# A two-layer graph kernel: GpSimd takes one of four layer-norm tiles, and four groups of values are prepared ahead of the first attention weights

## The chip, the cores and the metric

The kernel runs on one core of a Trainium2 chip. The metric is the time of one execution on the device in microseconds; lower is better. The core has TensorE (PE in the profile), VectorE (DVE), ScalarE (ACT), GpSimd (POOL) and SyncE (SP), each with a queue of its own that runs in order, and 16 DMA engines that move data between DRAM and SBUF. Engines wait for one another by semaphores. All queues, waits and buffers of this kernel are written out by hand.

## What is computed

Two graph attention layers over 8192 nodes with 128 features, each behind a layer norm and with a residual.

```python
h = maximum(layernorm(x), 0)
# layer 0
wh = h @ W
wh1 = wh @ a[:128];  wh2 = wh @ a[128:]
e = wh1 + wh2.T;  e = where(e > 0, e, 0.2 * e);  e = where(adj > 0, e, -9e15)
x = x + elu(softmax(e, axis=-1) @ wh)
# layer 1
h = maximum(layernorm(x), 0)
Qn = cos_normalize(h @ Wq.T);  Kn = cos_normalize(h @ Wk.T)
att = softmax(where(adj > 0, Kn @ Qn.T, -9e15), axis=1)
x = x + 0.5 * (att @ h) + 0.5 * h
```

`adj` is 8192 x 8192 int32, and each layer reads it whole.

## The kernel before

The 8192 nodes are 64 tiles of 128 nodes (`T = 64`), each a square of 128x128 float32. Four tiles are a group (`TG = 16` groups).

**Prologue.** x is loaded into `xs` (its memory is `q_buf` in the profile). VectorE takes the statistics of each tile (`bn_stats`, L638), works out scale and bias for 16 tiles at a time (`variance`, `scale_bias`, L603 to L617), and normalises each tile into one half of a ring of two groups (`norm1`, L626; the ring `h_ring` is part of `hl_buf` in the profile). TensorE transposes the four tiles of a group (`t1`, L925), ScalarE copies them out with the relu and sums them (`copy_h1t`, L359, with an accumulator read), TensorE multiplies them with the extended weights (`project`, L939), and ScalarE evicts the result to `v_buf` in two halves (`evac1`, L366). A half of the ring is free for group g once the transposes of group g - 2 are done (`s_h1t`). VectorE's loop is: normalise group g + 2, statistics of group g + 7, and at every fourth group the scales of the next 16 tiles. The last five groups have no statistics left beside them. ScalarE and TensorE each handle the groups in order; ScalarE loads the table of Exp (L387) behind the copy of group 14.

Then comes a row of small steps. VectorE finds the maxima of the logits' two parts over the nodes of each partition (L671 to L676), GpSimd takes the maximum over partitions (`partition_all_reduce`, L347), and VectorE and ScalarE form the factors: `f_col` for the values, `th_col` and `row_word` for the weights. SyncE writes the row words to DRAM (L270) and loads them back spread over all partitions, as `r_ring` (L276).

GpSimd's queue in the prologue is short: it builds the identity (L340, L342), fills two constants (L344, L345), and does the all-reduce. In the program the operations of L342 and L347 each have one instruction ahead of them that loads the engine code they need; in the profile it shows as two of MODIFY_POOL_CONFIG.

**Layer 0.** Eight chunks (`NC0`) of 1024 target nodes. In each, 32 units (`U0`): a unit is two tiles of source nodes, its adjacency (1 MB) lands in one of 8 slots of `ring`, ScalarE turns it into signs (L471), VectorE makes the weights with two SCALAR_TENSOR_TENSOR of 1024 elements (L788; the first waits for the signs, and in a chunk's first unit for `r_ring`), and TensorE does 48 matmuls of 128x129 (L993). SyncE refills a slot once TensorE has used it. "Mask u" and "sign u" below are L788 and L471 of unit u.

The values that TensorE multiplies with must be scaled and split in two float16 parts. This is done in 16 groups of four tiles (`ZT = 4`): `value_scaled` on VectorE (L714) writes a ring of two groups `vz_ring`, `value_high` on ScalarE (L401) writes the high part, `value_low` on VectorE (L720) the low part. Group q is needed at unit 2q. Groups 0 and 1 are prepared ahead of mask 0; the others stand between the masks of chunk 0, a scaling behind mask 2q - 4 and a low part behind mask 2q - 3. On ScalarE the high parts 0 and 1, the preset of the other set of sums (L408) and the signs follow each other. From chunk 1 on, parts of the epilogue of the chunk before (L731, L736, L740, L743, L749 and others) stand between the masks of a chunk.

**Layer 1.** Q and K are projected and normalised, and 16 blocks of 512 target nodes run over all sources: scores (L1059), exponential (L535), mask (L846), split (L541, L851) and values (L1076).

Of the kernel before, what the change touches and what calls it, by code (L numbers as in the profile page):

```python
# [53 lines left out]
ZT = 4  # L54
UNIT = 64.0
# [7 lines left out]
def graph_layers(nc, x, adj, w, wt, a, wqk, out):  # L63
    ctx = ExitStack()
    with ctx:
# [49 lines left out]
        vz_ring = scratch[:, 2 * C0:2 * C0 + 2 * ZT * (D + 1)].rearrange("p (r t c) -> p r t c", r=2, t=ZT)  # L115
# [27 lines left out]
        s_h1 = sem("h1_ready")  # L143
        s_h1t = sem("h1t_ready")
# [193 lines left out]
        @block.gpsimd  # L338
        def _(pool):
            nc.gpsimd.memset(ident[:, :], 0.0).then_inc(s_ident, 1)  # L340
            pool.wait_ge(s_ident, 1)
            nc.gpsimd.affine_select(out=ident[:, :], in_=ident[:, :], compare_op=ALU.not_equal, fill=1.0,  # L342
                                    base=0, pattern=[[-1, P]], channel_multiplier=1).then_inc(s_ident, 1)
            nc.gpsimd.memset(empty_w[:, :], EMPTY).then_inc(s_const, 1)  # L344
            nc.gpsimd.memset(u_buf[:, :, D:D + 2], 1.0).then_inc(s_const, 1)  # L345
            pool.wait_ge(s_ab, 5)
            nc.gpsimd.partition_all_reduce(ab_top[:, :], ab_max[:, :], P, bass.bass_isa.ReduceOp.max).then_inc(s_top, 1)  # L347
# [3 lines left out]
        def _(act):  # L351
# [47 lines left out]
            def value_high(q):  # L399
                act.wait_ge(s_vz, q + 1)  # L400
                nc.scalar.activation(v2_tiles[:, ZT * q:ZT * q + ZT, 0:D + 1], vz_ring[:, q % 2, :, :],  # L401
# [53 lines left out]
            def chunk(c, par):  # L455
                first = isinstance(c, int) and c == 0

                if first:
                    parts = {2 * q - 3: (lambda q=q: value_high(q)) for q in range(2, T // ZT)}
                    value_high(0)  # L460
                    value_high(1)
# [133 lines left out]
        def _(dve):  # L595
# [25 lines left out]
            def norm1(g):  # L621
                if g >= 2:
                    dve.wait_ge(s_h1t, g - 1)
                for k in range(4):
# [85 lines left out]
            def value_scaled(q):  # L710
                if q >= 2:
                    dve.wait_ge(s_vl, q - 1)
                f4 = f_col[:, ZT * q:ZT * q + ZT].unsqueeze(2).to_broadcast([P, ZT, D + 1])
                V.tensor_tensor(vz_ring[:, q % 2, :, :], v0[:, ZT * q:ZT * q + ZT, 0:D + 1], f4,  # L714
                                ALU.mult).then_inc(s_vz, 1)

            def value_low(q):
                dve.wait_ge(s_vh, q + 1)
                tiles = v2_tiles[:, ZT * q:ZT * q + ZT, :]
                V.tensor_tensor(tiles[:, :, VW:VW + D + 1], vz_ring[:, q % 2, :, :], tiles[:, :, 0:D + 1],  # L720
# [47 lines left out]
            def chunk(c, par):  # L768
                first = isinstance(c, int) and c == 0
                if first:  # L770
                    parts = {2 * q - 4: (lambda q=q: value_scaled(q)) for q in range(2, T // ZT)}
                    parts |= {2 * q - 3: (lambda q=q: value_low(q)) for q in range(2, T // ZT)}
                    value_scaled(0)
                    value_scaled(1)
                    value_low(0)
                    value_low(1)
# [138 lines left out]
        def _(pe):  # L915
# [12 lines left out]
            def t1(g, r, start=False):  # L928
                pe.wait_ge(s_h1, g + 1)
                if not start:  # L930
# [206 lines left out]
```

## Time and profile before

| | |
|---|---|
| median of 3 runs | 2218.35 us (2218.17 to 2219.93) |
| the profiled execution, by the clock outside | 2218.35 us |
| its span in the profile | 2216.6 us |
| TensorE busy | 2164.0 us, 98% |
| VectorE busy | 1978.9 us, 89% |
| ScalarE busy | 1641.7 us, 74% |
| GpSimd busy | 1.4 us |

Engines' times are busy times, and matmuls are pipelined with modelled ends, so a busy TensorE can still wait a little between matmuls; their count in a stretch tells more. The time in square brackets behind a row is how long the engine was idle before it, and what released it. Units of layer 0 are at 57.7 us (unit 0) to about 141.7 us (unit 28), and chunk 1 begins with unit 32.

### The profile page before, as it was taken

To read this page: it belongs to the slowest core of one execution; us is meant where nothing else is said; L and a number is where in the kernel's file an instruction comes from. 1 tells how busy PE (TensorE), PEld (TensorE's weight loads), DVE (VectorE), ACT (ScalarE), POOL (GpSimd) and SP (SyncE) were. 2 spreads that over 40 slices of the span, in tenths; PEclk is the share of its full clock that TensorE was granted. 3 is DMA by queue.
4 is the path that set the end of the run, shared out by engine and by line. 5 is a ranking of instruction groups with operands and counts; after the bars stand their busy time and mean duration, and the time that the engine had idled before them with its cause. 6 is when DMAs were issued, how large, how long until landed. Compare 5 with 4: busy or idle time off the path is not lost.

```text
span 2216.6 us, 66895 instructions
## 1 busy us (share of the span) xinstructions
PE 2164.0 (98%) x28181; PEld 1781.4 (80%) x28181; DVE 1978.9 (89%) x1685; ACT 1641.7 (74%) x1446; POOL 1.4 (0%) x9
## 2 busy tenths in 40 slices
PE   5999999999999979999999999999999999999998
PEld 4999999999999966777777777777777777777776
DVE  7999999999999799888888888888888888888887
ACT  5777778878788667777777777777777777777776
POOL 0000000000000000000000000000000000000000
PEclk9999999999999999999999999999999999999999
DMA  6899999999999824565565665665665555656653
GB/s 251 308 367 396 392 401 398 400 404 396 397 404 388 351 76 162 191 217 195 208 219 191 215 212 195 218 206 202 210 200 214 205 202 211 211 203 205 219 194 114
DMA packets 153490, 573.37 MB, mean 259 GB/s; under 512 B 9888, under 2 KB 10336, under 8 KB 152928
## 3 DMA queue, kind: packets, MB, share of 16 engines
q1 hardware_dynamic: 144096, 549.78, 67.8%
q10 hardware_dynamic: 9216, 20.98, 2.4%
q8 instruction: 140, 2.29, 0.4%
q14 instruction: 38, 0.31, 0.0%
HBM read 558.11 MB, written 12.62 MB: 257 GB/s over the span
## 4 chain that ended last, share of the span: by engine, by line
PE 88%; DVE 7%; issue 4%; ACT 1%; DMA 0%; DVEq 0%; POOL 0%; ACTq 0%; POOLq 0%
PE bank L1076 31%; PE bank L1059 30%; PE bank L993 26%; DVE ring L788 4%; DVE hl_buf L813 1%; DVE hl_buf L714 0%; DVE norm L802 0%; DVE v_buf L820 0%; DVE q_buf L820 0%; PE bank L1020 0%; ACT hl_buf L419 0%; ACT ring L535 0%; DMA r_ring<-a_rows 0%; DVE stats L749 0%; DVE norm L810 0%
## 5 line engine op out<-in xcount | busy, mean ns | idle before, releaser
L535 ACT ACTIVATE ring<-bank 128x1024 f32<-128x1024 f32 x512 | 523.7, 1023 | 358.5 <-PE bank L1059 358.3
L1076 PEld LDWEIGHTS bank<-u_buf,hl_buf 128*128 128x128 f16 x12288 | 721.5, 97 | 60.1 <-DVE hl_buf L851 0.3
L846 DVE SCALAR_TENSOR_TENSOR ring<-ring 128x2048 f32<-128x2048 int32 x256 | 586.8, 2292 | 176.5 <-ACT ring L535 176.5
L1076 PE MATMUL bank<-u_buf,hl_buf 128*128 (+2 forms) x12288 | 742.3, 220 | 0.2 <-DVE hl_buf L851 0.2
L993 PE MATMUL bank<-v_buf,ring 128*128 128x129 f16 (+1 forms) x12288 | 713.1, 220 | 8.3 <-DVE ring L788 7.7
L993 PEld LDWEIGHTS bank<-v_buf,ring 128*128 128x128 f16 x12288 | 708.2, 98 | 13.3 <-issue 12.4
L1059 PE MATMUL bank<-v_buf,q_buf 128*128 128x512 f16 x3072 | 704.9, 379 | 2.3 <-ACT ring L535 1.3
L788 DVE SCALAR_TENSOR_TENSOR ring<-r_ring,th_word,ring 128x1024 f32<-128x1024 f32 x512 | 620.8, 1283 | 25.2 <-ACT ring L471 22.3
L851 DVE TENSOR_TENSOR hl_buf<-ring,hl_buf 128x2048 f16<-128x2048 f32 x256 | 584.8, 2285 | 0.0
L471 ACT ACTIVATE ring<-ring 128x2048 f32<-128x2048 int32 x256 | 481.1, 1907 | 94.1 <-DMA ring<-adj 90.5
L1059 PEld LDWEIGHTS bank<-v_buf,q_buf 128*128 (+1 forms) x3072 | 290.0, 98 | 305.4 <-issue 2.5
L541 ACT ACTIVATE hl_buf<-ring 128x2048 f16<-128x2048 f32 x256 | 487.1, 1903 | 0.6 <-DVE ring L846 0.6
L1020 PE MATMUL bank<-wqk_sb,hl_buf 128*128 128x256 f32 x128 | 33.2, 405 | 12.1 <-DVE hl_buf L813 11.7
L1020 PEld LDWEIGHTS bank<-wqk_sb,hl_buf 128*128 128x128 f32 x128 | 23.9, 197 | 18.3 <-ACT hl_buf L477 7.4
L445 ACT ACTIVATE hl_buf<-q_buf,nbias,rstd 128x128 f32<-128x128 f32 x64 | 25.8, 483 | 8.5 <-DVE nbias L617 8.5
L925 PE MATMUL bank<-ident,hl_buf 128*128 128x128 f32 x128 | 20.6, 289 | 9.7 <-DVE hl_buf L626 9.6
L401 ACT ACTIVATE v_buf<-hl_buf 128x516 f16<-128x516 f32 x16 | 10.2, 641 | 25.9 <-DVE hl_buf L714 25.9
L419 ACT ACTIVATE hl_buf<-bank,den 128x128 f32<-128x128 f32 x64 | 17.3, 381 | 12.7 <-DVE den L731 12.7
L925 PEld LDWEIGHTS bank<-ident,hl_buf 128*128 128x128 f32 x128 | 15.6, 148 | 13.5 <-DVE hl_buf L626 8.2
L550 ACT ACTIVATE r_ring<-bank,den 128x128 f32<-128x128 f32 x64 | 18.1, 371 | 6.7 <-DVE den L868 6.7
L1031 PE MATMUL bank<-ident,hl_buf 128*128 128x128 f32 x128 | 17.3, 278 | 4.1 <-DVE v_buf L820 4.0
L491 ACT ACTIVATE hl_buf<-bank 128x1024 f32<-128x1024 f32 x16 | 16.4, 1024 | 6.5 <-PE bank L1020 6.5
(102 smaller groups left out, 399.0 us busy)
## 6 DMA issues: line engine op xcount, KB each, us to landing
ring<-adj SPq DMA_DIRECT2D x512, 1024.0 KB, 5.4
r_ring<-a_rows SPq DMA_DIRECT2D x8, 512.0 KB, 7.3
x_dram<-q_buf ACTq DMA_DIRECT2D x8, 512.0 KB, 7.4
h_dram<-hl_buf ACTq DMA_DIRECT2D x8, 512.0 KB, 7.3
hl_buf<-h_dram SPq DMA_DIRECT2D x16, 256.0 KB, 2.7
r_ring<-x_dram ACTq DMA_DIRECT2D x16, 256.0 KB, 3.9
r_ring<-h_dram ACTq DMA_DIRECT2D x16, 256.0 KB, 4.1
out<-r_ring ACTq DMA_DIRECT2D x16, 256.0 KB, 3.9
```

Source lines behind the costliest of these rows:

```text
L445: ins = nc.scalar.activation(h_buf[:, it * P:(it + 1) * P], xs[:, bass.ds(c * C0 + it * P, P)], ACT.Relu, bias=nbias[:, it:it + 1], scale= ...
L471: nc.scalar.activation(slot(k), slot(k, I32), ACT.Sign).then_inc(s_sg, 1)
L535: nc.scalar.activation(p_ring[:, k, hf * 1024:(hf + 1) * 1024], bank[:, 2 * hf:2 * hf + 2, :].rearrange("p b n -> p (b n)"), ACT.Exp, scal ...
L541: nc.scalar.activation(hl_buf[:, 0, k, :], p_ring[:, k, :], ACT.Copy).then_inc(s_ph, 1)
L788: ins = V.scalar_tensor_tensor(half, r_ring[:, par, :].rearrange("p (b n) -> p b n", b=2), th_word[:, 2 * u + jj:2 * u + jj + 1], half, AL ...
L846: V.scalar_tensor_tensor(p_ring[:, k, :], adj_ring[:, k, :], 0.0, p_ring[:, k, :], ALU.is_gt, ALU.mult).then_inc(s_m, 1)
L851: V.tensor_tensor(hl_buf[:, 1, k, :], p_ring[:, k, :], hl_buf[:, 0, k, :], ALU.subtract).then_inc(s_pl, 1)
L925: ins = nc.tensor.transpose(dst[:, f], src[:, f], ident[:, :])
L993: ins = mm(acc0(par, it), weights0(k, ps)[:, it // 4, jj, f], v2[:, bass.ds((2 * j + us) * VW, D + 1)], start=False, stop=False, skip_grou ...
L1020: ins = mm(qk_banks(r)[:, k * 2 * D:(k + 1) * 2 * D], ht_ring[:, r, k * P:(k + 1) * P], wqk_sb[:, :], start=True, stop=True)
L1059: ins = mm(bank[:, 2 * hf + m, :], q_buf[:, qs, bass.ds(j * P, P)], k_buf[:, ks, bass.ds(i * IW, IW)], start=(x == 0), stop=(x == 2))
L1076: ins = mm(o, hl_buf[:, ps, k, f], v.rearrange("p o c -> p (o c)"), start=head and m == 0 and it % 2 == 0 and (ps, us) == (0, 0), stop=tai ...
```

## The change

It has two parts, which touch different steps of the prologue.

First, of each group's four tiles VectorE normalises three, and GpSimd the fourth, into the same place of the ring and from the same scales. It waits for the scales of the 16 tiles and for the transposes that free the half of the ring; its own semaphore `s_h1p` is one more thing that TensorE waits for ahead of each group's transposes. Second, `vz_ring` holds four groups (`ZR = 4`), four groups of values are prepared ahead of mask 0, and the other twelve stand between the masks with a scaling behind mask 2(q - 4) and a low part behind the mask after it.

```diff
+ZR = 4
...
-        vz_ring = scratch[:, 2 * C0:2 * C0 + 2 * ZT * (D + 1)].rearrange("p (r t c) -> p r t c", r=2, t=ZT)
+        vz_ring = scratch[:, 2 * C0:2 * C0 + ZR * ZT * (D + 1)].rearrange("p (r t c) -> p r t c", r=ZR, t=ZT)
...
+        s_h1p = sem("h1_last_tile_ready")
...
             nc.gpsimd.memset(u_buf[:, :, D:D + 2], 1.0).then_inc(s_const, 1)
+            for g in range(TG):
+                pool.wait_ge(s_stat, len(LN) * (g // 4 + 1))
+                if g >= 2:
+                    pool.wait_ge(s_h1t, g - 1)
+                t = 4 * g + 3
+                nc.gpsimd.tensor_scalar(h_ring[:, g % 2, 3 * P:4 * P], xs[:, t * P:(t + 1) * P],
+                                        rstd[:, t:t + 1], nbias[:, t:t + 1], ALU.mult, ALU.add).then_inc(s_h1p, 1)
             pool.wait_ge(s_ab, 5)
...
                 if first:
-                    parts = {2 * q - 3: (lambda q=q: value_high(q)) for q in range(2, T // ZT)}
-                    value_high(0)
-                    value_high(1)
+                    parts = {2 * (q - ZR) + 1: (lambda q=q: value_high(q)) for q in range(ZR, T // ZT)}
+                    for q in range(ZR):
+                        value_high(q)
                     act.wait_ge(s_vsum, 2)
                     preset(1)
...
-                for k in range(4):
+                for k in range(3):
...
             def value_scaled(q):
-                if q >= 2:
-                    dve.wait_ge(s_vl, q - 1)
+                if q >= ZR:
+                    dve.wait_ge(s_vl, q - ZR + 1)
...
-                    parts = {2 * q - 4: (lambda q=q: value_scaled(q)) for q in range(2, T // ZT)}
-                    parts |= {2 * q - 3: (lambda q=q: value_low(q)) for q in range(2, T // ZT)}
+                    parts = {2 * (q - ZR): (lambda q=q: value_scaled(q)) for q in range(ZR, T // ZT)}
+                    parts |= {2 * (q - ZR) + 1: (lambda q=q: value_low(q)) for q in range(ZR, T // ZT)}
                     value_scaled(0)
-                    value_scaled(1)
-                    value_low(0)
-                    value_low(1)
+                    for q in range(1, ZR):
+                        value_scaled(q)
+                        value_low(q - 1)
+                    value_low(ZR - 1)
...
             def t1(g, r, start=False):
                 pe.wait_ge(s_h1, g + 1)
+                pe.wait_ge(s_h1p, g + 1)
```

On VectorE's queue, ahead of mask 0 and just behind it, the rows were these (hl_buf<-v_buf,f_col is a scaling, v_buf<-hl_buf,v_buf a low part, ring<-r_ring,th_word,ring half a mask):

```order
L714 TENSOR_TENSOR hl_buf<-v_buf,f_col 128x516 [waits factors_ready,words_step]
L714 TENSOR_TENSOR hl_buf<-v_buf,f_col 128x516
L720 TENSOR_TENSOR v_buf<-hl_buf,v_buf 128x4x129 [waits values_high] x2
L788 SCALAR_TENSOR_TENSOR ring<-r_ring,th_word,ring 128x2x512 [waits r_in0,mask_ready]
L788 SCALAR_TENSOR_TENSOR ring<-r_ring,th_word,ring 128x2x512
L714 TENSOR_TENSOR hl_buf<-v_buf,f_col 128x516 [waits values_low]
```

and in the changed kernel they are these:

```order
L723 TENSOR_TENSOR hl_buf<-v_buf,f_col 128x516 [waits factors_ready,words_step]
L723 TENSOR_TENSOR hl_buf<-v_buf,f_col 128x516
L729 TENSOR_TENSOR v_buf<-hl_buf,v_buf 128x4x129 [waits values_high]
L723 TENSOR_TENSOR hl_buf<-v_buf,f_col 128x516
L729 TENSOR_TENSOR v_buf<-hl_buf,v_buf 128x4x129 [waits values_high]
L723 TENSOR_TENSOR hl_buf<-v_buf,f_col 128x516
L729 TENSOR_TENSOR v_buf<-hl_buf,v_buf 128x4x129 [waits values_high] x2
L798 SCALAR_TENSOR_TENSOR ring<-r_ring,th_word,ring 128x2x512 [waits r_in0,mask_ready]
L798 SCALAR_TENSOR_TENSOR ring<-r_ring,th_word,ring 128x2x512
L723 TENSOR_TENSOR hl_buf<-v_buf,f_col 128x516 [waits values_low]
```

Two scalings and two low parts have moved ahead of mask 0; the scaling behind mask 0 is that of group 4, not of group 2.

On ScalarE's queue at the same place there stood, before (v_buf<-hl_buf is a high part, bank<-v_sum the preset, ring<-ring a sign):

```order
L401 ACTIVATE v_buf<-hl_buf 128x4x129 [waits values_scaled] x2
L408 ACTIVATE bank<-v_sum 128x387 [waits v_sum_ready]
L408 ACTIVATE bank<-v_sum 128x387
L408 ACTIVATE bank<-v_sum 128x258
L471 ACTIVATE ring<-ring 128x2048 [waits adj_in0]
```

The changed kernel has four of the first row there (as its L410) in place of two, and the preset and the signs behind them.

GpSimd's queue, from the identity to the all-reduce, is in the changed kernel (ISA is the load of engine code; ab_top<-ab_max is the all-reduce):

```order
L344 AFFINE_SELECT ident<-ident 128x128
L346 MEMSET empty_w 128x128
L347 MEMSET u_buf 128x64x2
L353 TENSOR_SCALAR hl_buf<-q_buf,rstd,nbias 128x128 [waits ln1_step] x2
L353 TENSOR_SCALAR hl_buf<-q_buf,rstd,nbias 128x128 [waits h1t_ready,ln1_step] x14
L356 ISA
L356 ISA ab_top<-ab_max 128x3 [waits ab_step]
```

The 16 tiles stand between the last memset and the load of code that belongs to the all-reduce; before the change that load followed the memset.

## Rows read from the trace of the kernel before

**Rows 1.** The page: busy time of each engine, and the chain by engine.

```profile
PE 2164.0 (98%) x28181; PEld 1781.4 (80%) x28181; DVE 1978.9 (89%) x1685; ACT 1641.7 (74%) x1446; POOL 1.4 (0%) x9
...
PE 88%; DVE 7%; issue 4%; ACT 1%; DMA 0%; DVEq 0%; POOL 0%; ACTq 0%; POOLq 0%
```

**Rows 2.** Waits, 0 to 62 us: who for whom, us, times, longest.

```profile
PE bank L993 <- DVE ring L788: 7.0, 1, 7.0
...
DVE ring L788 <- DMA r_ring<-a_rows: 2.7, 1, 2.7
```

**Rows 3.** Timeline of VectorE, 20.6 to 24.5 us: start, duration, line, count.

```profile
21.43 1.10 DVE L626 TENSOR_SCALAR hl_buf<-q_buf,rstd,nbias 128x128 f32<-128x128 f32 x4
...
23.22 1.10 DVE L626 TENSOR_SCALAR hl_buf<-q_buf,rstd,nbias 128x128 f32<-128x128 f32 x4
```

**Rows 4.** Timeline of all engines, 25 to 41 us, the last groups.

```profile
35.84 0.66 PE L925 MATMUL bank<-ident,hl_buf 128*128 128x128 f32 x4 [1.30 <-DVE hl_buf L626]
...
36.20 4.33 DVE L626 TENSOR_SCALAR hl_buf<-q_buf,rstd,nbias 128x128 f32<-128x128 f32 x16
...
38.18 0.61 ACT L359 ACTIVATE hl_buf<-bank 128x512 f32<-128x512 f32 x1
...
38.77 0.60 PE L925 MATMUL bank<-ident,hl_buf 128*128 128x128 f32 x4
...
39.52 0.61 ACT L359 ACTIVATE hl_buf<-bank 128x512 f32<-128x512 f32 x1
```

**Rows 5.** Timeline of GpSimd, 0.5 to 48 us.

```profile
10.09 0.28 POOL L342 TENSOR_SCALAR_AFFINE_SELECT ident<-ident 128x128 f32<-128x128 f32 x1 [9.16 <-issue]
...
10.48 0.20 POOL L345 MEMSET u_buf<- 128x128 f16 x1
47.05 0.39 POOL L347 PARTITION_ALL_REDUCE ab_top<-ab_max  x1 [36.36 <-DVE ab_max L676]
```

**Rows 6.** Instructions of L342, then L347: durations in ns, first and last start.

```profile
L342 POOLq MODIFY_POOL_CONFIG  x2: 11/11/11, 1.1 to 1.2; - x2
...
L347 POOLq MODIFY_POOL_CONFIG  x2: 1/1/1, 10.9 to 10.9; - x2
```

**Rows 7.** Timeline of all engines, 49 to 56 us, up to mask 0.

```profile
49.71 1.30 DVE L714 TENSOR_TENSOR hl_buf<-v_buf,f_col 128x516 f32<-128x516 f32 x2
50.44 1.24 ACT L401 ACTIVATE v_buf<-hl_buf 128x516 f16<-128x516 f32 x2 [1.26 <-DVE hl_buf L714]
51.11 1.30 DVE L720 TENSOR_TENSOR v_buf<-hl_buf,v_buf 128x516 f16<-128x516 f32 x2
...
51.59 1.20 ACT L408 ACTIVATE bank<-v_sum 128x387 f32<-128x387 f32 x3
52.72 3.69 ACT L471 ACTIVATE ring<-ring 128x2048 f32<-128x2048 int32 x2
55.12 1.28 DVE L788 SCALAR_TENSOR_TENSOR ring<-r_ring,th_word,ring 128x1024 f32<-128x1024 f32 x1 [2.70 <-DMA r_ring<-a_rows]
```

**Rows 8.** TensorE by stretch: length, busy and matmuls, granted clock, DMA share, GB/s.

```profile
57.70:62.80 5.10, 5.05 (x48) 0.51 0.01 3
...
87.70:141.70 54.00, 53.64 (x866) 1.00 0.95 357
141.70:183.00 41.30, 41.29 (x720) 1.00 1.01 381
...
183.00:211.80 28.80, 28.04 (x484) 1.00 1.02 406
```

**Rows 9.** Timelines: VectorE from 139 us, its L736, and TensorE from 140 us.

```profile
139.05 19.26 DVE L788 SCALAR_TENSOR_TENSOR ring<-r_ring,th_word,ring 128x1024 f32<-128x1024 f32 x16
...
168.77 0.69 DVE L736 TENSOR_SCALAR hl_buf<-hl_buf 128x1024 f32<-128x1024 f32 x1
...
186.53 22.28 PE L993 MATMUL bank<-v_buf,ring 128*128 x384 [0.59 <-DVE ring L788]
208.97 6.23 PE L993 MATMUL bank<-v_buf,ring 128*128 x104 [0.17 <-DVE ring L788]
```

More of the change, by code:

```diff
@@ L400, in value_high @@
                 act.wait_ge(s_vz, q + 1)
-                nc.scalar.activation(v2_tiles[:, ZT * q:ZT * q + ZT, 0:D + 1], vz_ring[:, q % 2, :, :],
+                nc.scalar.activation(v2_tiles[:, ZT * q:ZT * q + ZT, 0:D + 1], vz_ring[:, q % ZR, :, :],
                                      ACT.Copy).then_inc(s_vh, 1)
@@ L710, in value_scaled @@
             def value_scaled(q):
-                if q >= 2:
-                    dve.wait_ge(s_vl, q - 1)
+                if q >= ZR:
+                    dve.wait_ge(s_vl, q - ZR + 1)
                 f4 = f_col[:, ZT * q:ZT * q + ZT].unsqueeze(2).to_broadcast([P, ZT, D + 1])
-                V.tensor_tensor(vz_ring[:, q % 2, :, :], v0[:, ZT * q:ZT * q + ZT, 0:D + 1], f4,
+                V.tensor_tensor(vz_ring[:, q % ZR, :, :], v0[:, ZT * q:ZT * q + ZT, 0:D + 1], f4,
                                 ALU.mult).then_inc(s_vz, 1)
@@ L719, in value_low @@
                 tiles = v2_tiles[:, ZT * q:ZT * q + ZT, :]
-                V.tensor_tensor(tiles[:, :, VW:VW + D + 1], vz_ring[:, q % 2, :, :], tiles[:, :, 0:D + 1],
+                V.tensor_tensor(tiles[:, :, VW:VW + D + 1], vz_ring[:, q % ZR, :, :], tiles[:, :, 0:D + 1],
                                 ALU.subtract).then_inc(s_vl, 1)
```

## The prediction

> **What bounds the kernel now.** I read the page's busy line and its chain first [rows 1]. The reader is to see that TensorE is busy for 98% of the span and that the chain of work that ended last is 88% TensorE, on three lines of matmuls that this change does not touch. So the edits can only act in front of those matmuls: on the moment at which the first matmul on weights (L993) starts, and on the holes between L993's matmuls in the first two chunks. The prologue is the first 57.7 us, 2.6% of the span; nobody should expect much of it.
>
> The waits of the first 62 us come next [rows 2]. TensorE waits 7.0 us for VectorE's first masked weights (L788), and VectorE waits 2.7 us of that for the row factors that a DMA spreads over all partitions. GpSimd sits idle 36.4 us ahead of its all-reduce, until the maxima are there [rows 5]. So there is one line of dependence: layer norm, transposes, projection, then ab_max, GpSimd's all-reduce, the row words, their trip through DRAM, mask 0, matmul 0.
>
> In the steady part of the first layer norm VectorE never idles: four normalisations (L626) take 1.0 of the 1.79 us from one group's start to the next, bn_stats (L638) the rest [rows 3]. From the twelfth group on it is otherwise: VectorE runs its last 16 tiles in one go, while ScalarE takes a group every 1.34 us (38.18, 39.52), with no wait in front, and TensorE keeps that pace [rows 4]. There ScalarE (copy of the transposed tile, accumulator read, two evictions) is the bound, not VectorE.
>
> **Part 1, a quarter of the normalising on GpSimd.** VectorE loses 16 of 64 tiles. One costs 4.33 / 16 = 0.27 us [rows 4]. The tiles that count are those ahead of the point where ScalarE takes over. The transposes of group 11 start at 35.84, after a wait of 1.30 us for L626; from there the projection of group 10, the transposes of group 12 and ScalarE's copies follow one another [rows 4]. Groups 0 to 11 lie ahead: 12 x 0.27 = **3.2 us off**. The new period is 1.79 - 0.27 = 1.52 us, still over ScalarE's 1.34, so VectorE stays the bound there and all of it counts. The tiles of groups 12 to 15 are worth nothing: ScalarE hides them.
>
> What is added: 16 operations on GpSimd, none of whose kind is in the trace. The nearest row is the select on a tile of the same 128x128 float32, 0.28 us; a memset (0.20) and the all-reduce (0.39) stand on either side [rows 5]. I take 0.28. From the transposes of group g - 2, which free the buffer, to the end of VectorE's own three tiles of group g, there are about 2.2 us (two periods of 1.52 less some 0.8 for the transposes), and one period is 1.52, so GpSimd has to be five times slower than that row to be late. The wait on the new semaphore stands on TensorE's queue ahead of each group's transposes, with the next group's projection behind it; it costs nothing as long as GpSimd is done first. Group 12 is the tightest: its scales are ready only as VectorE starts on it, 3 x 0.27 = 0.8 us against 0.28. A collision between the two engines is a rival below; its bounds are nothing and 12 x 0.28 = 3.4 us.
>
> Now what is queued behind them on GpSimd. Ahead of the all-reduce stands a load of engine code: L347 has two MODIFY_POOL_CONFIG of its own, at 10.9 us, like those of L342 at 1.1 to 1.2 us [rows 5, 6]. Before, this load had 36 us of cover. After the change it stands behind the last of the 16 tiles, which has to wait for the transposes of group 13. In the old frame of time these end at 38.77 + 0.60 = 39.37 [rows 4]; plus 0.1 for the semaphore and 0.28 for the tile, plus the 0.2 that lies between the last memset's end (10.68) and the load (10.9) [rows 5, 6], it is 39.95 us. What does a load cost? The one price in the trace is the first: from 1.2 (the second instruction of L342) to 10.09, 8.9 us in which GpSimd did nothing [rows 5, 6]. The second is bounded by 0 and by 36. I take 8.9, the one row. Then the all-reduce starts at 48.85 and not at 47.05 [rows 2, 5]: **1.8 us on**. Both times move with the 3.2 us above, so their distance stays. All that follows (row words, DRAM, mask 0) hangs on the all-reduce and moves by the same amount.
>
> The Trainium skill (GPSIMD Engine Reference, Instruction dispatch) puts the first call to a freshly loaded kernel at about 6 us. This case's trace shows 8.9 us for the first load, beside x coming in; by the page's figure, as an estimate, the load would be over at 45.9, under the 47.05, and the 1.8 us would go from the sum.
>
> **Part 2, four groups of values ahead of the first weights.** Before: VectorE scales two groups from 49.71 (0.60 each from start to start), ScalarE makes the high parts (0.60 each), VectorE the low parts from 51.11, done at 52.41, and idles until 55.12, when the row factors have landed. ScalarE goes on at 51.59 with the preset of the other sums and at 52.72 with the signs of units 0 and 1 [rows 7]. After: scaled 0, 1, low 0 (51.11), scaled 2 (51.71), low 1 (52.3), scaled 3 (52.9, written at 53.6), low 2, low 3. ScalarE's high part 2 runs from 52.5, high part 3 from 53.7 to 54.3. VectorE is through at 55.0, just in its old idle time. But ScalarE is not: preset and signs stand behind high part 3 on its queue. Before, the second high part ended at 51.68 and the first sign at 52.72 + 3.69 / 2 = 54.57 [rows 7], 2.9 later. Now it ends at 54.3 + 2.9 = 57.2, and mask 0 needs it. So mask 0 starts at 57.3, not 55.12: **2.2 us on**. ScalarE takes the place of the DMA as what mask 0 waits for. If the all-reduce is late too, both shift together; the terms add.
>
> What it saves: in the first chunk VectorE has, every second unit, one scaling and one low part more than its masks. TensorE ran 866 matmuls in the 54.0 us from 87.7 to 141.7, and 720 in the 41.3 us after it, when VectorE had only masks [rows 8]. With 48 matmuls to a unit that is 2.99 against 2.75 us. These slower units end at unit 27 before and at unit 23 after: 4 x 0.24 = **1.0 us off**. At the start of the chunk nothing changes: TensorE's first 48 matmuls take 5.1 us at a granted clock of 0.51, that is 1.2 GHz, after some 7 us without work [rows 2, 8], and by 87.7 it keeps VectorE's pace, that is, it has caught up [rows 8]; this part only moves.
>
> A second saving follows from the first. Once VectorE has only masks, it does a unit in (19.26 - 0.08) / 8 = 2.40 us and gains 0.35 us on TensorE in each [rows 9]. It spends this lead on the epilogue of chunk 0. Before, the lead falls short twice: TensorE waits for L788 at 186.53 and 208.97 [rows 9], and from 183.0 to 211.8 it does 484 matmuls, which at 17.43 a us take 27.8 of the 28.8 us [rows 8]. Four more units of lead are 1.4 us, more than is missing: **1.0 us off**, bounds 0 and 1.0.
>
> **The sum**: -3.2 + 1.8 + 2.2 - 1.0 - 1.0 = -1.2 us. The profiled execution took 2218.35 us by the clock outside, of which 2216.6 are its span; it is also the median of the three runs. So the forecast is 2217.1 us.
>
> **The rivals.** (1) The load of code is hidden: it takes under 7.1 us (39.95 to 47.05). For it: at 1.2 us the DMA engines begin to carry x, at 40 us they are still, so the second load may well be quicker than the first. Against it: only the 8.9. It gives 2217.1 - 1.8 = 2215.3 us.
>
> (2) VectorE and GpSimd get in each other's way: slower than before. In the steady part GpSimd's tile becomes ready just as VectorE starts on its own three (the transposes end some 0.8 us after a group's normalising, and VectorE's bn_stats between two groups take as long). If each of GpSimd's tiles stops VectorE for its 0.28 us, 12 x 0.28 = 3.4 us go and part 1 is worth nothing: 2217.1 + 3.4 = 2220.5 us (2218.7 with a hidden load). It decides from 0.1 us lost in each group on (1.2 / 12). What speaks for it: L736's tensor_scalar of 1024 elements takes 0.69 us [rows 9], while two tensor_tensor of 516 (L714) take 1.30 [rows 7]: the single-input operation runs at twice the rate and so may take more of the memory's ports. What speaks against: the operations here are short and back to back, and VectorE may keep its turn until it comes to bn_stats.
> The Trainium skill (SBUF — State Buffer, Who interferes with whom) says that tensor_scalar can enter a mode that takes the port pair shared with GpSimd, and that whichever starts first holds it for the whole instruction. No run here shows the two side by side; that rule speaks against this change, and applied to every group it gives the 2220.5 us.
>
> (3) The holes at 186 and 209 stay, since something other than VectorE's lead sets them: 2217.1 + 1.0 = 2218.1 us.
>
> (4) GpSimd is far slower at this operation than at the select, over 1.5 us a tile. Then it bounds all groups: at 2.2 us a tile, 12 x 0.7 = 8 us more, 2225 us. The rows of 0.2 to 0.4 us speak against it.
>
> **How the numbers follow.** Forecast 0.40 (2217.1); hidden load 0.22 (2215.3); collision 0.20, in part or in full (up to 2220.5); holes stay 0.12 (2218.1); slow GpSimd 0.03; other 0.03. The range is 2214.8 to 2220.6: it leaves out the last two and the tails of the others. A measurement of this kernel tells about 0.2%, 4.4 us, from no change. None of the first four reaches that, so: same 0.93, faster 0.02, slower 0.05.
>
> **What would show it.** In the profile of the changed kernel: L626 with 48 tiles and groups 1.52 us apart (collision: 1.8, with L626 longer than 0.34 us); the last transposes about 3.2 us earlier; the all-reduce waiting not for ab_max but for nothing the profile shows, with about 8.9 us between its MODIFY_POOL_CONFIG and its start; mask 0 waiting for ScalarE's sign (L471) and not for the DMA, about 2.3 us after the row factors have landed; units 2.75 us long from unit 24 on; no wait of L993 at 186 and 209. It would be wrong if GpSimd's tiles take over 1.5 us, or if later chunks, whose holes I leave as they are, answer to the new phase by more than 2 us.

## The result, and the profile after

| | before | after |
|---|---|---|
| median (lowest to highest of 22 runs each), us | 2218.67 (2217.13 to 2221.81) | 2215.14 (2213.66 to 2216.63) |
| the profiled execution, its span, us | 2218.35, 2216.6 | 2215.16, 2213.4 |

The ratio is 0.9985, with an interval of 0.9978 to 0.9991. So the change is worth 3.5 us by the medians and 3.2 by the spans, 0.15%, where 1.2 was forecast. The time is 2.0 us under the forecast and beside the first rival's 2215.3. The interval is 2.0 to 4.9 us off: the first rival's 3.0 lies in it, the forecast's 1.2 does not.

The page of the changed kernel, busy time and chain by engine, against [rows 1]:

```profile
PE 2162.9 (98%) x28181; PEld 1783.2 (81%) x28181; DVE 1974.9 (89%) x1669; ACT 1641.8 (74%) x1446; POOL 10.0 (0%) x25
...
PE 94%; DVE 3%; issue 1%; ACT 1%; POOL 0%; DVEq 0%; POOLq 0%; ACTq 0%
```

TensorE is as busy as before. GpSimd has 8.6 us more, VectorE 4.0 less. The change acts ahead of the bound, as it had to.

The layer norm first: the changed kernel's timeline of VectorE, 9 to 24 us (start, duration, line, count; L635 normalises, L647 is bn_stats, L624 the reciprocal root). It answers to [rows 3].

```profile
17.62 0.25 DVE L624 RECIPROCAL rstd<-small 128x16 f32<-128x16 f32 x1 [0.36 <-ACT small L381]
...
18.79 0.84 DVE L635 TENSOR_SCALAR hl_buf<-q_buf,rstd,nbias 128x128 f32<-128x128 f32 x3
19.55 0.86 DVE L647 BATCH_NORM_STATS2 hl_buf<-q_buf 128x6 f32<-128x128 f32 x4
20.33 0.84 DVE L635 TENSOR_SCALAR hl_buf<-q_buf,rstd,nbias 128x128 f32<-128x128 f32 x3
```

Groups are 1.54 us apart, not 1.79: 0.25 off each. But at 17.62 there is a wait of 0.36 us for ScalarE's root (L381), which stands behind a copy on ScalarE's queue; before, VectorE came to that reciprocal at 18.48, without a wait. One step has become later, the first: TensorE's first transposes start at 11.88, released by GpSimd's tile, where VectorE had released them at 11.49 (timelines of all engines, first the kernel before, then the changed one).

```profile
11.49 2.05 PE L925 MATMUL bank<-ident,hl_buf 128*128 128x128 f32 x8 [3.67 <-DVE hl_buf L626]
11.88 1.94 PE L935 MATMUL bank<-ident,hl_buf 128*128 128x128 f32 x8 [4.20 <-POOL hl_buf L353]
```

The transposes of group 11, which the forecast took as the last that VectorE sets, start here, and GpSimd's last tile and its all-reduce after them (timeline of all engines, 30 to 60 us, against [rows 4, 5]):

```profile
32.97 0.66 PE L935 MATMUL bank<-ident,hl_buf 128*128 128x128 f32 x4 [1.04 <-DVE hl_buf L635]
...
36.62 0.62 POOL L353 TENSOR_SCALAR hl_buf<-q_buf,rstd,nbias 128x128 f32<-128x128 f32 x1 [0.70 <-PE bank L935]
...
44.13 0.39 POOL L356 PARTITION_ALL_REDUCE ab_top<-ab_max  x1 [6.88 <-DVE ab_max L685]
```

35.84 became 32.97, and 47.05 became 44.13: 2.9 us off at both, so nothing was lost between the two, and no load held up the all-reduce. The instructions of L353 and L356 (ns lowest/median/highest, first and last start):

```profile
L353 POOL TENSOR_SCALAR hl_buf<-q_buf,rstd,nbias x16: 443/542/627, 11.2 to 36.6; 128x128 f32<-128x128 f32 x16
```
```profile
L356 POOLq MODIFY_POOL_CONFIG  x2: 5/5/5, 37.4 to 37.5; - x2
```

The load begins at 37.5, as [rows 6] had it at 10.9, and the all-reduce starts 6.6 us later, the moment the maxima are there. Now the stretch up to mask 0, against [rows 7] (the same timeline; L410 makes high parts, L417 presets, L480 is the sign, L729 a low part, L798 the mask, L1004 the matmul on weights):

```profile
50.62 1.48 DVE L729 TENSOR_TENSOR v_buf<-hl_buf,v_buf 128x516 f16<-128x516 f32 x2
50.74 0.64 ACT L410 ACTIVATE v_buf<-hl_buf 128x516 f16<-128x516 f32 x1 [0.57 <-DVE hl_buf L723]
51.28 1.20 ACT L417 ACTIVATE bank<-v_sum 128x387 f32<-128x387 f32 x3
52.42 3.69 ACT L480 ACTIVATE ring<-ring 128x2048 f32<-128x2048 int32 x2
54.42 2.48 DVE L798 SCALAR_TENSOR_TENSOR ring<-r_ring,th_word,ring 128x1024 f32<-128x1024 f32 x2 [2.31 <-ACT ring L480]
...
57.05 3.19 PE L1004 MATMUL bank<-v_buf,ring 128*128 128x129 f16 x28 [8.42 <-DVE ring L798]
```

VectorE is through with the low parts at 52.1 and waits 2.31 us, no longer for the DMA but for ScalarE's sign. The first matmul is at 57.05, before at 57.75: of the 2.9 us, 2.2 are given back. TensorE by stretch, against [rows 8] (length, busy and matmuls of TensorE; weight loads; VectorE; ScalarE; GpSimd; granted clock, DMA share, GB/s):

```profile
57.00:62.80 5.80, 5.75 (x61) 5.78 (x62) 5.80 (x6) 4.24 (x3) 0.00 (x0) 0.58 0.02 4
126.00:141.70 15.70, 15.70 (x271) 15.50 (x271) 15.70 (x14) 14.92 (x9) 0.00 (x0) 1.00 0.99 364
141.70:183.00 41.30, 41.30 (x724) 41.30 (x722) 40.44 (x50) 31.79 (x29) 0.00 (x0) 1.00 1.02 392
183.00:211.80 28.80, 28.80 (x506) 28.80 (x504) 27.70 (x27) 23.45 (x19) 0.00 (x0) 1.00 1.01 401
```

From 183.0 to 211.8 there are 506 matmuls where there were 484, with no idle time; the waits of L993 at 186.53 and 208.97 [rows 9] have no successor.

Where the time came from shows best in the start of TensorE's matmuls on unit u, read from the trace of each kernel (us). Units are counted through the chunks, 32 to each, so units 43 and 52 lie in chunk 1, unit 192 begins chunk 6, and "last" is the last of these matmuls in layer 0:

| kernel | u0 | u24 | u28 | u43 | u52 | u192 | last |
|---|---|---|---|---|---|---|---|
| before | 57.75 | 129.72 | 141.71 | 183.02 | 208.97 | 595.33 | 772.69 |
| changed | 57.05 | 129.02 | 140.01 | 181.32 | 206.10 | 592.05 | 769.12 |
| part 1 alone | 54.48 | 126.45 | 138.44 | 179.75 | 205.69 | 591.70 | 768.76 |
| part 2 alone | 59.93 | 131.88 | 142.88 | 184.19 | 208.96 | 595.03 | 772.42 |

Changed less before: -0.7 at unit 0, -1.7 at unit 28 (four units of 2.75 in place of 3.00), -2.9 at unit 52 (the two holes), -3.6 at the end of layer 0, and -3.2 over the span.

### The profile page after: what moved, and what is told of

It is laid out like the page before. It is cut to its first block, busy times and chain, and to the rows that moved or that the text cites. A ratio compares the mean times of both kernels' runs of the same rounds, so it can differ in the third digit from the quotient of the medians.

```text
span 2213.4 us, 66910 instructions
## 1 busy us (share of the span) xinstructions
PE 2162.9 (98%) x28181; PEld 1783.2 (81%) x28181; DVE 1974.9 (89%) x1669; ACT 1641.8 (74%) x1446; POOL 10.0 (0%) x25
## 4 chain that ended last, share of the span: by engine, by line
PE 94%; DVE 3%; issue 1%; ACT 1%; POOL 0%; DVEq 0%; POOLq 0%; ACTq 0%
PE bank L1004 32%; PE bank L1087 31%; PE bank L1070 30%; DVE hl_buf L823 1%; PE bank L1031 0%; DVE norm L812 0%; DVE v_buf L830 0%; DVE hl_buf L647 0%; DVE hl_buf L635 0%; PE bank L935 0%; DVE q_buf L830 0%; PE bank L950 0%; ACT ring L544 0%; DVE ring L798 0%; DVE norm L820 0%
## 5 line engine op out<-in xcount | busy, mean ns | idle before, releaser
L1004 PE MATMUL bank<-v_buf,ring 128*128 128x129 f16 (+1 forms) x12288 | 711.4, 220 | 8.6 <-DVE ring L798 8.4
L1004 PEld LDWEIGHTS bank<-v_buf,ring 128*128 128x128 f16 x12288 | 707.9, 98 | 12.0 <-issue 11.1
L798 DVE SCALAR_TENSOR_TENSOR ring<-r_ring,th_word,ring 128x1024 f32<-128x1024 f32 x512 | 619.7, 1277 | 25.5 <-ACT ring L480 25.3
L480 ACT ACTIVATE ring<-ring 128x2048 f32<-128x2048 int32 x256 | 481.5, 1908 | 101.2 <-DMA ring<-adj 97.7
L410 ACT ACTIVATE v_buf<-hl_buf 128x516 f16<-128x516 f32 x16 | 10.2, 641 | 23.3 <-DVE hl_buf L723 23.3
L935 PE MATMUL bank<-ident,hl_buf 128*128 128x128 f32 x128 | 20.6, 290 | 6.7 <-POOL hl_buf L353 4.2
```

Of the source, the lines that this page charges most:

```text
L480: nc.scalar.activation(slot(k), slot(k, I32), ACT.Sign).then_inc(s_sg, 1)
L798: ins = V.scalar_tensor_tensor(half, r_ring[:, par, :].rearrange("p (b n) -> p b n", b=2), th_word[:, 2 * u + jj:2 * u + jj + 1], half, AL ...
L935: ins = nc.tensor.transpose(dst[:, f], src[:, f], ident[:, :])
L1004: ins = mm(acc0(par, it), weights0(k, ps)[:, it // 4, jj, f], v2[:, bass.ds((2 * j + us) * VW, D + 1)], start=False, stop=False, skip_grou ...
```

## The experiments

Each expectation names the theories that it sets against each other. The time of the kernel before, run beside them, was 2218.72, 2218.55 and 2218.66 us in the three sets. Lines of an experiment's rows are its own.

### One part at a time

Part 1 alone is the changed kernel with the old depth of the value ring:

```diff
-ZR = 4
+ZR = 2
```

> Part 1 alone: GpSimd takes a tile of each group, values are prepared in two groups as before (ZR = 2). Theory A (the terms add): the maxima are ready 2.9 us earlier than before, mask 0 starts 2.9 us earlier (52.2 us) and waits for the DMA of the row factors as before; the slower units still end at unit 27, and TensorE still waits for L788 near unit 43 and unit 51, since VectorE's lead is what it was. Time 2.9 us under before, -0.13%. Rival (the holes come from something else, such as the phase of the adjacency loads): one or both holes are gone here too, and the time is 3.5 to 4 us under before.

Measured: 2214.82 us, ratio 0.9983 (0.9974 to 0.9992). Its timeline, 40 to 58 us:

```profile
43.71 0.39 POOL L356 PARTITION_ALL_REDUCE ab_top<-ab_max  x1 [6.88 <-DVE ab_max L685]
...
51.86 2.48 DVE L798 SCALAR_TENSOR_TENSOR ring<-r_ring,th_word,ring 128x1024 f32<-128x1024 f32 x2 [2.78 <-DMA r_ring<-a_rows]
54.48 3.74 PE L1004 MATMUL bank<-v_buf,ring 128*128 128x129 f16 x33 [5.75 <-DVE ring L798]
```

and one of its waits, 140 to 240 us (in total, times, longest):

```profile
PE bank L1004 <- DVE ring L798: 0.8, 2, 0.6
```

Mask 0 waits for the DMA again, unit 0 starts 3.3 us earlier than before, and that stays to unit 52; the holes ahead of units 44 and 52 are still there. By the medians part 1 is 3.9 us under before, a number that the rival had named; the rows decide against the rival, which wanted a hole gone, and the interval (1.8 to 5.8 us off) holds both numbers. The changed kernel, with part 2, is no faster than part 1 alone: so the whole gain is part 1's.

Part 2 alone takes GpSimd's tiles away and gives VectorE four again:

```diff
-            for g in range(TG):
...
-                nc.gpsimd.tensor_scalar(h_ring[:, g % 2, 3 * P:4 * P], xs[:, t * P:(t + 1) * P],
-                                        rstd[:, t:t + 1], nbias[:, t:t + 1], ALU.mult, ALU.add).then_inc(s_h1p, 1)
...
-                for k in range(3):
+                for k in range(4):
...
-                pe.wait_ge(s_h1p, g + 1)
```

> Part 2 alone: four groups of values ahead of mask 0, VectorE normalises all tiles. Theory A: mask 0 starts 2.2 us later than before (57.3 us), held by ScalarE's first sign; units at 3.00 us end at unit 23, not 27 (1.0 us back), and the holes at units 43 and 51 are gone (1.2 us back). Time equal to before within 0.3 us. Rival (the delay of mask 0 is swallowed, so part 2 is a gain of its own): 2 us under before. Rival (the holes are not set by VectorE's lead): they stay, and the time is 1.2 us over before.

Measured: 2218.99 us, ratio 0.9998 (0.9988 to 1.0007). Its timeline shows what mask 0 waits for:

```profile
57.30 1.28 DVE L791 SCALAR_TENSOR_TENSOR ring<-r_ring,th_word,ring 128x1024 f32<-128x1024 f32 x1 [2.31 <-ACT ring L473]
```

Unit 0 starts 2.2 us later than before, unit 28 1.2 later, unit 52 at the same time. Part 2 gives back by unit 52 just what it costs at the start. Part 1 alone and the changed kernel meet in the same way (205.69 and 206.10): both parts together are worth what the first is worth alone.

### What a load of GpSimd's code costs

The forecast took 8.9 us and put 1.8 of it on the path. Four kernels call a second, unused all-reduce (`probed`) ahead of the real one, so that the load ends where it can be seen; the real one then needs none. In the first, built on the kernel before, the load has its old place behind the memsets:

```diff
             nc.gpsimd.memset(u_buf[:, :, D:D + 2], 1.0).then_inc(s_const, 1)
+            pool.wait_ge(s_probe, 1)
+            nc.gpsimd.partition_all_reduce(probed[:, :], probe[:, :], P, bass.bass_isa.ReduceOp.max).then_inc(s_probe, 1)
             pool.wait_ge(s_ab, 5)
```

> Before, with one more all-reduce of a constant 128x3 tile on GpSimd just behind its memsets, so that the load of code that sits at 10.9 us shows its end. While x and the adjacency are still being loaded. Theory A (a load of code takes about 6 us when it is not the first): the added all-reduce starts 5 to 6.7 us after the load's instruction. Theory B (every load costs what the first did): 8.9 us. The total time stays as before.

In the second, built on the changed kernel, the same two lines stand behind the 16 tiles:

```diff
                                         rstd[:, t:t + 1], nbias[:, t:t + 1], ALU.mult, ALU.add).then_inc(s_h1p, 1)
+            pool.wait_ge(s_probe, 1)
+            nc.gpsimd.partition_all_reduce(probed[:, :], probe[:, :], P, bass.bass_isa.ReduceOp.max).then_inc(s_probe, 1)
             pool.wait_ge(s_ab, 5)
```

> The changed kernel, with the same added all-reduce of a constant tile behind GpSimd's 16 tiles, when the DMA engines are still. The profile of the changed kernel bounds this load from above, at 6.65 us. Theory A: 5 to 6.6 us, as in the early probe, so the traffic of the DMA engines does not matter. Theory B (the traffic made the first load long): clearly shorter than in the early probe, under 5 us. The total time stays that of the changed kernel.

Single runs: 2218.18 and 2214.94 us. The early one, the start of its load and of the unused all-reduce:

```profile
L351 POOLq MODIFY_POOL_CONFIG  x2: 7/7/7, 11.3 to 11.4; - x2
```
```profile
20.87 0.38 POOL L351 PARTITION_ALL_REDUCE probed<-probe  x1 [9.73 <-issue]
```

and the late one:

```profile
L360 POOLq MODIFY_POOL_CONFIG  x2: 7/7/7, 37.6 to 37.6; - x2
```
```profile
43.52 0.38 POOL L360 PARTITION_ALL_REDUCE probed<-probe  x1 [6.11 <-issue]
44.30 0.37 POOL L362 PARTITION_ALL_REDUCE ab_top<-ab_max  x1 [0.40 <-DVE ab_max L691]
```

The same load took 9.5 us at 11.4 and 5.9 us at 37.6. The late figure settles the term of the sum: from 37.5 the load is over at 43.4, the maxima come at 44.0, so it is hidden with some 0.6 us to spare. Of the theories neither came as written. The early load is long, over theory B's 8.9. The late one is clearly shorter, which theory A had excluded, but not under the 5 us of theory B. So the question is why the two differ. At 11.4 the 16 DMA engines were busy (share 1.01, 409 GB/s from 11 to 21 us), at 37.7 still (0.00). If it is this traffic that makes the load long, each can be turned into the other by moving the adjacency's loads. Two more kernels do that. The early probe with the first eight held back until it is done:

```diff
+            sp.wait_ge(s_probe, 2)
             for k in range(RING0):
```

> The early probe (before, with an added all-reduce behind the memsets, which took 9.5 us from the load's instruction at 11.4 us), with the first eight adjacency loads held back until that all-reduce is done. Only the rest of x is still being loaded, up to about 15 us. Traffic theory (a load of code shares the DMA engines with the data): 6 to 7.5 us. Rival (a load early in the kernel is slow for another reason): 9.5 us again.

and the late probe with them held back into its stretch:

```diff
+            sp.wait_ge(s_h1t, 12)
             for k in range(RING0):
```

> The late probe (the changed kernel, with an added all-reduce behind GpSimd's 16 tiles, which took 5.9 us), with the first eight adjacency loads held back until the transposes of group 11 are done, at about 33 us, so that the DMA engines are busy at 37 to 44 us. Traffic theory: 8.5 to 10 us from the load's instruction to the added all-reduce, which makes the real all-reduce, with the maxima ready at 44.1, about 3 us late. Rival: 5.9 us again, and the all-reduce in time.

The quiet one (2217.51 us, single run), its load and its unused all-reduce:

```profile
L352 POOLq MODIFY_POOL_CONFIG  x2: 8/8/8, 11.6 to 11.6; - x2
```
```profile
18.65 0.38 POOL L352 PARTITION_ALL_REDUCE probed<-probe  x1 [7.27 <-issue]
```

The busy one (2221.54 us, single run), and its stretch of the load (columns as above):

```profile
L361 POOLq MODIFY_POOL_CONFIG  x2: 6/6/6, 37.3 to 37.4; - x2
```
```profile
47.29 0.38 POOL L361 PARTITION_ALL_REDUCE probed<-probe  x1 [10.15 <-issue]
47.60 0.44 POOL L363 PARTITION_ALL_REDUCE ab_top<-ab_max  x1
```
```profile
37.00:47.00 10.00, 4.55 (x37) 3.97 (x35) 1.21 (x9) 5.55 (x17) 0.15 (x1) 0.92 1.01 410
```

At one place the load went from 9.5 to 7.0 us as the DMA share fell from 1.01 to 0.34 (11 to 19 us; x is still coming in for the first two of the 7.0 us, at a share of 0.99, and nothing in the last two), at the other from 5.9 to 9.9 as it rose from 0.00 to 1.01. Each is one execution, but both went as the traffic theory had said and against its rival: it is the traffic, not the place. By which way the traffic lengthens a load no trace shows; during the late one, from 37.6 to 43.5, the DMA queues hold no packet at all.

The busy kernel is also the forecast's exposed load made real: its all-reduce starts at 47.60, 3.5 us after the changed kernel's. Its first matmul, at 63.16, is later by 6.1 us. To the 3.5 come 4.8 for the write of the row words to DRAM, which stands among the adjacency's loads, less the 2.2 that mask 0 waits for ScalarE anyway (issues of the busy kernel, 50 to 60.5 us, then of the changed one, 46 to 54.4: KB each, us from issue to landing):

```profile
a_rows<-hl_buf SPq DMA_DIRECT2D x1, 32.0 KB, 6.6
```
```profile
a_rows<-hl_buf SPq DMA_DIRECT2D x1, 32.0 KB, 1.8
```

The last of this set takes the cover away from the load in the kernel before, by a small memset that waits for the maxima and stands ahead of the load:

```diff
             pool.wait_ge(s_ab, 5)
+            nc.gpsimd.memset(probe[:, :], 1.0).then_inc(s_probe, 1)
             nc.gpsimd.partition_all_reduce(ab_top[:, :], ab_max[:, :], P, bass.bass_isa.ReduceOp.max).then_inc(s_top, 1)
```

> Before, with a memset on GpSimd that waits for the maxima, so that the load of code stands behind them and nothing covers it. The late probe measured 5.9 us for it. Theory A (every us that the all-reduce starts late is a us of the whole): the all-reduce starts 6.0 us later than before and the time is 6.0 us over before, +0.27%. Rival (the row factors and mask 0 have slack behind the all-reduce): less than 4 us over before.

Measured: 2225.27 us, ratio 1.0031 (1.0019 to 1.0043). Its timeline of GpSimd, and the start of its load:

```profile
47.19 0.10 POOL L349 MEMSET probe<- 128x3 f32 x1 [36.05 <-DVE ab_max L679]
53.05 0.38 POOL L350 PARTITION_ALL_REDUCE ab_top<-ab_max  x1 [5.77 <-issue]
```
```profile
L350 POOLq MODIFY_POOL_CONFIG  x2: 11/11/11, 47.5 to 47.5; - x2
```

An uncovered load costs 6.0 us at the all-reduce (53.05 against 47.05; the load itself is 5.5 of them, from 47.5, beside still DMA engines), 6.4 at unit 0 (64.12) and 6.7 in the time. The forecast's mechanism was therefore a real one: what stands ahead of the load on GpSimd decides whether it is paid. Only its size was wrong.

### Versions that go further

If ScalarE's sign is what mask 0 waits for, it can be made earlier. This is the changed kernel with the sign of unit 0 ahead of the high parts, in ScalarE's idle time behind the last eviction, and with the preset behind the sign of unit 2:

```diff
+            sign(0, 0, 0)
             act.wait_ge(s_vsum, 1)
...
+                    parts[2] = lambda: preset(1)
...
                     act.wait_ge(s_vsum, 2)
-                    preset(1)
...
+                    if not (first and u == 0):
+                        sign(c, u, k)
```

> The changed kernel, with ScalarE's sign of unit 0 moved ahead of the factors (into its idle time behind the last eviction) and the preset of the other sums moved behind the sign of unit 2. If mask 0 waits only because preset and sign stand behind the four high parts (Theory A), it starts when the row factors have landed and VectorE's low parts are done, 2.0 to 2.2 us earlier than in the changed kernel, and the whole gain of part 2 is kept: 2.0 to 2.2 us under the changed kernel, 5.2 to 5.6 under before. Rival (the delay only moves, since VectorE's lead is bounded by the adjacency loads or by ScalarE later): mask 0 is earlier but unit 52 of TensorE is not, and the time is that of the changed kernel.

Measured: 2213.11 us, ratio 0.9976 (0.9967 to 0.9985). Its timeline, 40 to 58 us:

```profile
43.34 1.91 ACT L401 ACTIVATE ring<-ring 128x2048 f32<-128x2048 int32 x1
...
52.60 2.48 DVE L803 SCALAR_TENSOR_TENSOR ring<-r_ring,th_word,ring 128x1024 f32<-128x1024 f32 x2 [0.22 <-DMA r_ring<-a_rows]
```

Mask 0 starts 1.8 us earlier and the time is 2.0 us under the changed kernel's: with the wait for ScalarE gone, VectorE is through with four low parts just 0.2 us before the row factors land. Counted from each kernel's all-reduce, mask 0 comes 8.2 us behind it here, 10.3 in the changed kernel and 8.1 before: of the 2.2 us that part 2 costs at the start, 2.1 were ScalarE's queue. The rival is out as well, since unit 52 starts at 204.27, 1.8 us earlier too.

GpSimd's idle time invites a second tile:

```diff
-                t = 4 * g + 3
...
+                for k in range(2, 4):
+                    t = 4 * g + k
...
-                for k in range(3):
+                for k in range(2):
...
-                pe.wait_ge(s_h1p, g + 1)
+                pe.wait_ge(s_h1p, 2 * g + 2)
```

> The changed kernel, with GpSimd taking two of each group's four tiles. Theory A (VectorE bounds the groups up to group 11, GpSimd waits for nobody but the buffer): VectorE's period falls from 1.54 by another 0.27 us, the maxima are ready 2.2 to 3.0 us earlier than in the changed kernel; the part that is missing to 3.2 goes to ScalarE, which needs 1.34 us a group, and to group 12, where GpSimd's two tiles take 1.0 us against VectorE's 0.54. Rival (GpSimd and VectorE share a resource, and with twice the tiles VectorE is stopped): L626's tiles grow over 0.34 us and the maxima are ready less than 1.5 us earlier.

Measured, a single run: 2215.61 us. Timeline of VectorE, 17 to 26 us (L636 normalises two tiles):

```profile
17.64 0.25 DVE L625 RECIPROCAL rstd<-small 128x16 f32<-128x16 f32 x1 [0.88 <-ACT small L382]
...
18.80 0.80 DVE L636 TENSOR_SCALAR hl_buf<-q_buf,rstd,nbias 128x128 f32<-128x128 f32 x2
19.51 0.86 DVE L648 BATCH_NORM_STATS2 hl_buf<-q_buf 128x6 f32<-128x128 f32 x4
20.29 0.58 DVE L636 TENSOR_SCALAR hl_buf<-q_buf,rstd,nbias 128x128 f32<-128x128 f32 x2
```

GpSimd over the same stretch, with the all-reduce:

```profile
18.20 1.75 POOL L354 TENSOR_SCALAR hl_buf<-q_buf,rstd,nbias 128x128 f32<-128x128 f32 x4 [3.19 <-DVE nbias L627]
20.68 0.95 POOL L354 TENSOR_SCALAR hl_buf<-q_buf,rstd,nbias 128x128 f32<-128x128 f32 x2 [0.73 <-PE bank L936]
...
42.71 0.39 POOL L357 PARTITION_ALL_REDUCE ab_top<-ab_max  x1 [6.45 <-DVE ab_max L686]
```

The all-reduce moves by 1.4 us, not by the 2.2 or more expected, and under the 1.5 that the rival had named. VectorE's tiles are no longer than before in the median (341 ns), so the rival's reason covers a part at most. The first quarter gives nothing: VectorE waits 0.88 us for ScalarE's root and reaches the reciprocal at 17.64, the changed kernel at 17.62. The two quarters behind it take 6.77 us each, where the changed kernel takes 7.60. In each, VectorE is pushed once: where GpSimd does four tiles in a row, VectorE's pair takes 0.80, elsewhere 0.58 us.

The 1.4 us reach unit 0 (55.64) and unit 64 (237.74 against 239.15), but unit 192 starts at 592.21 against 592.05, and the time is 0.5 us over the changed kernel's. What takes them back between chunk 2 and chunk 6 no run shows; it is one execution.

Both together:

> Both edits together: two of four tiles on GpSimd, and the early sign with the late preset. Theory A: the two gains add, 4.2 to 5.2 us under the changed kernel, 7.5 to 8.7 us under before (-0.34 to -0.39%). The load of code ahead of the all-reduce (5.9 us with still DMA engines) starts later against the maxima by the longer work of GpSimd on its last tiles; 6.6 us lay between them, so up to 0.5 us of it may come through.

Measured: 2212.62 us, ratio 0.9975 (0.9966 to 0.9984), the lowest median. Unit 0 starts at 53.00, 4.8 us before the old 57.75, and layer 0 ends 7.3 us earlier. The time is 5.9 us under the kernel before, where 7.5 or more was expected. Of the missing 1.6 us, 0.4 are the maxima: the all-reduce starts at 42.33, 1.8 us ahead of the changed kernel's, not 2.2. The profiled span is 6.5 us shorter, so 0.8 is lost behind layer 0, and 0.4 lies outside the span (2212.24 us with a span of 2210.1, where the kernel before has 2218.35 with 2216.6). Why these two are lost no run shows. Against the early sign alone it is not told apart by the time: 0.5 us, with their intervals one on the other, though unit 0 starts 2.2 us earlier. The early sign needs only one GpSimd tile a group and is the plainer of the two.

## Why the prediction was right or wrong

| step of the forecast | forecast, us | measured, us | from |
|---|---|---|---|
| 12 tiles off VectorE | -3.2 | -2.9 | transposes of group 11, 35.84 to 32.97 |
| load of code exposed | +1.8 | 0 | all-reduce 47.05 to 44.13, also -2.9 |
| sign behind two more high parts | +2.2 | +2.2 | unit 0: -0.7; part 2 alone: +2.2 |
| four units without value work | -1.0 | -1.0 | unit 28: -1.7 |
| holes ahead of units 44 and 52 | -1.0 | -1.2 | unit 52: -2.9 |
| later units, rest | 0 | -0.3 | span: -3.2 |

**The step that failed** is the price of the load: "I take 8.9, the one row". Its place and what hides it were right; the load does stand behind the last tile, from 37.5 on, and uncovered it costs (2225.27 us). But it takes 5.9 us there, and 6.5 were free. The row it was priced by came from a stretch in which the DMA engines carried x (share 0.92 from 1.2 to 10.1 us). The forecast knew that the engines are still at 40 us, wrote it down for the first rival and left the term at the one row nevertheless. A row from beside full engines is a bound from above for a load beside still ones, and not its middle. The Trainium skill's figure (GPSIMD Engine Reference, Instruction dispatch), about 6 us, agrees with the 5.5 to 5.9 us measured beside still engines; beside full ones the runs show 9.5 to 9.9, and there the measurement decides.

The chain of work of the changed kernel does not settle this: it has a piece of 6.55 us of issue on GpSimd from 37.48 on, as it has one of 36.04 from 10.91 on before, where nobody doubts the cover. Only an all-reduce that waits for nothing else shows where the load ends.

**-3.2 that was -2.9.** The groups lost 0.25 us each, not 0.27, and the first quarter is where the rest stayed: four groups in, VectorE should have been 1.1 us ahead and was 0.84 (19.63 to 18.79, one period before 21.43 [rows 3]), after a wait of 0.36 for ScalarE's root; eight more groups of 0.25 make the 2.9. The forecast looked at who is late in the steady groups and not at the handover of scales between them. A few tenths of this are one execution against another: in the four kernels with the new prologue and nothing in the all-reduce's way it starts at 43.71 to 44.40, in the four with the old one at 46.41 to 47.05, and the means are 2.7 us apart.

**The new wait** on TensorE "costs nothing as long as GpSimd is done first". For the first group GpSimd is not: its tile stands behind the first load of code, the select and two memsets, starts at 11.21, and the transposes come 0.4 us later than before (11.88 against 11.49). ScalarE's copy of group 2 is 0.3 later with them (16.80 against 16.46), and the root stands behind it. That this makes the wait of 0.36 is not shown: in part 1 alone the transposes were as late (11.83), and VectorE did not wait at 17.14.

**GpSimd's tile** takes 0.54 us, not the select's 0.28. In the steady groups that lay within the slack the forecast had named (five times 0.28).

**The collision (rival 2)** did not come in the changed kernel: VectorE's tiles take 341 ns in the median and 399 at most. There it is GpSimd that gives way. Its tile takes 0.44 us beside bn_stats (25.77: two in 0.88) and 0.55 to 0.63 beside VectorE's normalising. With four tiles in a row VectorE loses 0.22 us once a quarter. But it can be VectorE, and "No run here shows the two side by side" overlooked a row of the kernel before: there GpSimd's select and memsets, from 10.09 to 10.68, stand beside VectorE's first tiles, one of which takes 689 ns. In the late probe the same stretch costs VectorE 0.39 us on its first six tiles (source L626 of the kernel before; then VectorE's timelines, late probe and changed kernel):

```profile
L626 DVE TENSOR_SCALAR hl_buf<-q_buf,rstd,nbias x64: 324/340/689, 10.1 to 40.2; 128x128 f32<-128x128 f32 x64
```
```profile
10.14 2.02 DVE L641 TENSOR_SCALAR hl_buf<-q_buf,rstd,nbias 128x128 f32<-128x128 f32 x6
```
```profile
9.96 1.63 DVE L635 TENSOR_SCALAR hl_buf<-q_buf,rstd,nbias 128x128 f32<-128x128 f32 x6
```

In the late probe one of the six takes 794 ns, and GpSimd's select and memsets beside it 0.28, 0.20 and 0.20 us; in the changed kernel none of the six is long, and the three take 0.34, 0.29 and 0.32. So one of the two engines waits, and it can be either. The Trainium skill (SBUF — State Buffer, Who interferes with whom) has the engine that starts first hold the pair for a whole instruction. The traces agree that one of them is held up. Which started first does not tell which it is: in the late probe the long tile starts at 10.14 and the select at 10.26, though GpSimd's starts are rough in a profile. That VectorE stands still in every group, which gave the 2220.5 us, no run shows: the changed kernel's groups are 1.54 us apart.

**The holes (rival 3)** went, and part 2 alone removes them as well, so VectorE's lead does set them. Rival 4 fell with the 0.54 us. The time lies in the range, and it fell as forecast; 0.15% is under what the forecast had called telling, and 22 runs each resolve it. The terms other than the load are met within 0.3 us each, so the load's 1.8 is most of the 2.0 that the total missed by.

## What to carry to other kernels

Before an engine's idle time is filled, look at what else that wait was covering: here it was a load of engine code that stands in the queue just ahead of the first instruction that needs it, and that slides back with every instruction put before it. When the only row for a cost comes from another stretch, compare what the shared resources did in both, and let the difference choose the side; an unused call of the same instruction measures such a load for a few lines. And work that is prepared earlier to unburden a steady phase is paid at the start of it on every queue it stands on, ScalarE's here: count it there, and move the one piece that the start waits for ahead of it.

## What the runs showed of the hardware

- A load of GpSimd's code takes 5.5 to 5.9 us beside still DMA engines, 7.0 at a DMA share of 0.34, and 9.5 to 9.9 at 1.0, each at one of two places in the program; the program's first load took 8.9 at 0.92.
- GpSimd's tensor_scalar on a 128x128 float32 tile with two scalars per partition takes 0.44 us beside bn_stats, and 0.55 to 0.63 beside VectorE's tensor_scalar, which then took 0.34 as before. Where GpSimd ran a select and two memsets at full speed, one of VectorE's tensor_scalar took 0.67 to 0.79 us.
- A DMA that writes 32 KB to DRAM took 1.8 us from issue to landing beside still DMA engines, and 6.6 in the kernel with the busy load, where the DMA share was 1.03 from 50 to 54 us.
